# Graph transformer kernel: half of the stack loads and some small sums on GpSimd's side, a ones column for layer 2's denominators, longer and additional filler matmuls, and a new plan of the order

## The diff under test

1. The k half of the stack loads is issued from GpSimd (two steps `stack_load` of three transfers each), the q half stays with SyncE; each half has its own semaphores.
2. `split_rest`, `split_lo` and `add3` (the residual of layer 3, until now inside `pv3_out`) may be planned on VectorE or GpSimd. The new plan has 6 of the 8 split sums and 2 of the 3 `add3` on GpSimd.
3. `rel_masks` no longer has to come after the statistics of layer 0's second norm in the plan.
4. In layer 2 the row sums of exp come from a column of ones beside `wh` (product 129 columns wide), not from `accum_out` of exp; the reciprocal reads them from PSUM after the product.
5. `WARMING` goes from 7 to 10, and in graph 1's layer 3 fillers are put into every planned pause of TensorE, up to 0.25 us before its end.
6. `STARTS` and `ENGINES` are new. The last step of all was planned at 195.00 us and now is at 193.68; graph 1's first score was planned at 45.33 and now is at 43.87.

```diff
-    "split_rest": {VECTOR: 0.36}, "split_lo": {VECTOR: 0.36},
+    "split_rest": {VECTOR: 0.36, GPSIMD: 0.8}, "split_lo": {VECTOR: 0.36, GPSIMD: 0.8}, "add3": {VECTOR: 0.35, GPSIMD: 0.85},
-    "pv3_out": {VECTOR: 0.66}
+    "pv3_out": {VECTOR: 0.55}
+    "stack_load": {GPSIMD: 2.2},
-WARMING = 7
+WARMING = 10
+END_ROOM = 0.25
+END_STAGES = "h3", "targets3", "turn", "sum3", "pv3T"
...
+            for g in range(GROUPS):
+                add("stack_load", b, g, step, ("stack_load", b, g - 1) if g else None)
...
-            add("rel_masks", b, r, ("rel_masks", b, r - 1) if r else None, ("rel", 0, (r, PARTS - 1)) if b else last0, ("stats", b, (1, 0)))
+            add("rel_masks", b, r, ("rel_masks", b, r - 1) if r else None, ("rel", 0, (r, PARTS - 1)) if b else last0)
...
-                norm(b, 5, c // BLOCKS, *outs[-BLOCKS:])
+                norm(b, 5, c // BLOCKS, add("add3", b, c // BLOCKS, *outs[-BLOCKS:]))
...
-            if fill and gap > WARM_GAP and not turned and free_at > 0:
+            ending = b == BATCH - 1 and stage in END_STAGES and (stage != "turn" or n[0] == 3)
+            if ending:
+                bank_free = end["evac", turned[-2][1], turned[-2]] + HOP
+                fill = math.ceil((start[step] - max(free_at, bank_free) - END_ROOM) / WARM_COST)
+                if fill > 0:
+                    order.append((TENSOR, "warm", 0, (len(turned), fill)))
+            elif fill and gap > WARM_GAP and not turned and free_at > 0:
...
+        def split_rest(engine, b, half):
+            rows = chunks_of(half)
+            engine.wait_ge(y0_hi[b][half], 1)
+            if b:
+                engine.wait_ge(y0_lo[b - 1][half], 1)
+            engine.tensor_tensor(y0_rest[:, rows], y0[:, rows], y0_parts[:, 0, rows], ALU.subtract)\
+                .then_inc(y0_diff[b][half], 1)
...
+        def add3(engine, b, half):
+            rows = chunks_of(half)
+            for c in range(C)[rows]:
+                engine.wait_ge(*gat_taken(b, f"pv3T{c}"))
+            engine.tensor_tensor(t_s[b][:, rows], t_s[b][:, rows], y2[b][:, rows], ALU.add).then_inc(added3[b], 1)
...
             for g in range(GROUPS):
-                load_stack(sp, slice(g * G0, (g + 1) * G0), stack_loaded[g])
+                load_stack(sp, 0, g)
...
+            def stack_load_step(_b, g):
+                pool.wait_ge(parts_stored, 16 * 2 * 3)
+                load_stack(pool, 1, g)
...
+                for b in range(BATCH):
+                    nc.gpsimd.memset(wh[b][:, :, P:], 1.0).then_inc(augmented, 1)
...
-                    ins = nc.tensor.matmul(ps[:, 0:P], probsT[:, t % TURNED_DEEP, cj, :], wh[b][:, cj, :],
+                    ins = nc.tensor.matmul(ps[:, 0:P + 1], probsT[:, t % TURNED_DEEP, cj, :], wh[b][:, cj, :],
...
-                    col = den_column(tile)
+                    summed = {"accum_out": den[tile[1]][:, den_column(tile)]} if tile[0] == 3 else {}
...
-                dve.wait_ge(exp_done, NUMBER[2, b, 0, c] + 1)
-                link(nc.vector.reciprocal(rden[b][:, c:c + 1], den[b][:, c:c + 1]))
+                ps, read = gat_take(b, f"sum2{c}")
+                link(nc.vector.reciprocal(rden2[b][:, c:c + 1], ps[:, P:P + 1]))
```

More of the change, by code:

```diff
@@ L7 @@
+import math
 from contextlib import ExitStack
@@ L73 @@
     "down_out": {VECTOR: 0.45},
-    "split_rest": {VECTOR: 0.36}, "split_lo": {VECTOR: 0.36}, "rel_masks": {VECTOR: 0.6}, "relout_out": {VECTOR: 0.45},
+    "split_rest": {VECTOR: 0.36, GPSIMD: 0.8}, "split_lo": {VECTOR: 0.36, GPSIMD: 0.8}, "add3": {VECTOR: 0.35, GPSIMD: 0.85}, "rel_masks": {VECTOR: 0.6}, "relout_out": {VECTOR: 0.45},
     "masks": {VECTOR: 1.4}, "h3_out": {VECTOR: 0.52},
-    "pv2": {VECTOR: 0.5}, "pv3_out": {VECTOR: 0.66}, "block_stats": {VECTOR: 0.75}, "block_norm": {VECTOR: 0.27},
-    "rstd": {GPSIMD: 0.75}, "block_rstd": {GPSIMD: 0.65}, "residual0": {GPSIMD: 2.6},
+    "pv2": {VECTOR: 0.5}, "pv3_out": {VECTOR: 0.55}, "block_stats": {VECTOR: 0.75}, "block_norm": {VECTOR: 0.27},
+    "rstd": {GPSIMD: 0.75}, "block_rstd": {GPSIMD: 0.65}, "residual0": {GPSIMD: 2.6}, "stack_load": {GPSIMD: 2.2},
     "residual1": {GPSIMD: 0.7}, "residual2": {GPSIMD: 0.7}}
 HOP = 0.2
-WARMING = 7
+WARMING = 10
 HELD = 3
@@ L139, in all_needs @@
                 bank = masked0[bank_before(b * T0 + t)]
-                last_score = add("score", b, tile, last_score, bank, ("qk_lo", b, 1) if tile[2] % G0 == 0 else None)
+                last_score = add("score", b, tile, last_score, bank, ("stack_load", b, tile[2] // G0) if tile[2] % G0 == 0 else None)
             last_mask = add("mask", b, tile, last_score, last_mask, biased[tile[3]])
@@ L382 @@
 STARTS = [
[55 rows of a table removed]
[55 rows of a table added]
 ]
 ENGINES = (
-    "gvvvvtvtststsvtvtvtvstsvstsvstsvststtvstsvstsvstsvstvtstvstsvstsvstvvststtvstsvstsvstvvstststvstsvst"
-    "svstvvstvttvstsvstsvstsvstvtstvstsvstvvstsvststtvstvvstsvstsvstststvtstvvvgvgtstvtsttvvvgvvgvgsvsvtv"
-    "tstvvvgvgtstvtsttvvvgvvgvgsvsvvvvvttttttsttttttsttttttsttttttsttvvgvttvvgvvgtstststvtvsststvvsststvv"
-    "gvvsststvvsststvvgvtstvtstvtstststsvsstvvsstvvsstsvsstststvvsstsvsstvvsstvvsstvtstvvgvvsstsvsstvvsst"
-    "vvsstststvvsstsvsstsvsstvvsstvtstvvgvggvtsvsvtsvsvtvtvststvststvstvtvststtvststvststvststvstststvsts"
-    "tvststvststvststtvststvststvstvtvstststvststvststvstvtvststtvststvststvststvstvtstvstvtvststvststvst"
-    "vttvstvtvststvststvstststvtstvvvgvgtstststtvvvgvvgvgsvsvtvtstvvvgvgtstststtvvvgvvgvgsvsvvvvvttttttvt"
-    "tttttvttttttvttttttvttvvgvttvvgvvtstststvtvsstvtvvsstvtvvgvvsststvvsststvvgvtstvtstvttttsvsstvvsstvv"
-    "sstvvsstvtstvvsstvvsstvvsstvvsstvtstvvgvvsstvvsstvvsstvvsstvtstvvgvvsstvvsstvvsstsvsstststvvgv"
+    "gvvvvtstststsvtvtvtvstsvstsvstsvststtvstvvstsvstsvstststvstsvstsvstvvstvttvstsvstsvstsvstvtstvstsvst"
+    "svstsvstvttvstsvstsvstvvstststvstsvstsvstvvststtvstvvstsvstsvstststvtstvvvgvgtstststtvvvgvvgvgsgsgtv"
+    "tstvvvgvgtststvttvvvgvvgvgsgsgvvvvttttttsttttttvttttttvttttttsttvvgvttvvgvvgtstvtststvsststvvsststvv"
+    "gvvsststvvsststvvgvtstvtstvtstststsvsstvvsstvvsstsvsstststvvsstvvsstsvsstsvsstvtstvvvgvvsstsvsstvvss"
+    "tvvsstststvvsstsvsstvvsstsvsstvtstvgvgvggvtsvsvtsvsvggtvtvststvstvtvststvststtvstvtvstvtvststvststst"
+    "vststvststvststvstvttvststvststvststvstststvstvtvstvtvststvststtvststvststvststvstvtstvststvststvstv"
+    "tvststtvststvststvstvtvstststvtstvvvgvgtstststtvvvgvvgvgsgsgtvtstvvvgvgtstststtvvvgvvgvgsvsvvvvvtttt"
+    "ttvttttttsttttttvttttttvttvvgvttvvgvvtstvtstvtvsstvtvvsstvtvvgvvsststvvsststvvgvtstvtstvttttsvsstvvs"
+    "stvvsstvvsstvtstvvsstvvsstvvsstvvsstvtstvgvgvvsstvvsstvvsstvvsstvtstvvgvvsstvvsstvvsstsvsstststvvgv"
 )
@@ L475 @@
 VALUE = [("wv", P), ("bv", P)]
-STACK_LOADS = 2 * len(set(Q_PARTS))
+STACK_LOADS = len(set(Q_PARTS))
 PREP = [("wq", P), ("wk", P), ("bq", 1), ("bk", 1), ("w3", P), ("w2gT", P), ("a2", 2), ("a3", 2 * H3), ("b3c", 1)]
@@ L536, in build @@
         targets = [s.rearrange("p (h j) -> p h j", j=N) for s in (stack_f, wide_f)]
-        scratch = sb("scratch", [P, 5 * N])
+        scratch = sb("scratch", [P, 5 * N + C])
         qk_rest = scratch[:, 0:2 * N].rearrange("p (s i) -> p s i", s=2)
         parts = scratch[:, 2 * N:5 * N].bitcast(bf16).rearrange("p (s q i) -> p s q i", s=2, q=3)
-        gat_s = [scratch, sb("gat_s", [P, 5 * N])]
-        wh, h3, y2 = ([s[:, k * N:(k + 1) * N].rearrange("p (c d) -> p c d", c=C) for s in gat_s] for k in range(3))
-        y2T, pv3_s = ([s[:, k * N:(k + 1) * N] for s in gat_s] for k in (3, 4))
+        gat_s = [scratch, sb("gat_s", [P, 5 * N + C])]
+        wh = [s[:, 0:N + C].rearrange("p (c d) -> p c d", c=C) for s in gat_s]
+        h3, y2 = ([s[:, k * N + C:(k + 1) * N + C].rearrange("p (c d) -> p c d", c=C) for s in gat_s] for k in (1, 2))
+        y2T, pv3_s = ([s[:, k * N + C:(k + 1) * N + C] for s in gat_s] for k in (3, 4))
         bias0 = each("bias0_", [P, C, N], bf16)
@@ L550, in build @@
         probsT = sb("probsT", [P, TURNED_DEEP, C, P])
-        negmax, den = sb("negmax", [P, TILES0]), each("den_g", [P, T2 + T3])
-        rden0, rden = sb("rden0", [P, C, H0]), each("rden_g", [P, T2 + T3])
+        negmax, den = sb("negmax", [P, TILES0]), each("den_g", [P, T3])
+        rden0, rden = sb("rden0", [P, C, H0]), each("rden_g", [P, T3])
+        rden2 = each("rden2_", [P, T2])
         ctx_s = sb("ctx_s", [P, H0 // G0, N])
@@ L580, in build @@
         hi_ready, rest_ready, mid_ready, lo_ready = sem("hi_ready"), sem("rest_ready"), sem("mid_ready"), sem("lo_ready")
-        parts_stored, stack_loaded = sem("parts_stored"), [sem(f"stack_loaded{g}") for g in range(GROUPS)]
+        parts_stored, stack_loaded = sem("parts_stored"), [[sem(f"stack_loaded{side}{g}") for g in range(GROUPS)] for side in "qk"]
         ident_h_ready = sem("ident_h_ready")
@@ L594, in build @@
         y0_hi, y0_diff, y0_mid, y0_lo = by_half("y0_hi"), by_half("y0_diff"), by_half("y0_mid"), by_half("y0_lo")
-        stored = sem("stored")
```

(90 more changed lines are left out.)

## The program it belongs to

```python
# L0: transformer block, 8 heads of 16
allowed = (adj > 0) | (adj.T > 0) | eye
attn = softmax(where(allowed, (q * scale) @ k.T, -inf))
x1 = ln(x + (attn @ v) @ Wo.T + bo); y = ln(x1 + relu(x1 @ W1.T + b1) @ W2.T + b2)
x = ln(x + y)
# L1: relations
x = ln(x + sum((adj == r + 1) @ x @ weight[r] for r in range(4)) + bias)
# L2: graph attention, one head
Wh = x @ W
e = leaky_relu((Wh @ a1)[:, None] + (Wh @ a2)[None, :], 0.2)
x = ln(x + softmax(where(adj > 0, e, NEG_INF)) @ Wh)
# L3: graph attention, 4 heads of 32
h = x @ W.T + b
logits = leaky_relu(l_src[:, None] + l_dst[None, :], 0.2)      # per head
x = ln(x + concat(softmax(where(adj == 1, logits, NEG_INF)) @ h))
```

## The kernel as it stood

| | before |
|---|---|
| time, median of 3 runs | 202.17 us (202.0 to 203.23) |
| profiled execution, its own time | 201.15 us |
| its span, slowest core | 199.3 us (cores 198.6 to 199.3) |
| granted clock, mean of each core | 0.972 to 0.988 |
| PE busy | 177.4 us (89%) |
| DVE busy | 170.0 us (85%) |
| ACT busy | 154.6 us (78%) |
| POOL busy | 47.2 us (24%) |

### Profiler output for the unedited kernel

How to read it: one execution, slowest core, us unless ns; L and a number is a source line. 1 busy time by engine, 2 the same in 40 slices (tenths; PEclk the granted TensorE clock), 3 DMA queues, 4 the chain that set the end, 5 groups by cost and what they waited for, 6 DMA issues and landing times.

```text
span 199.3 us, 5243 instructions; the slowest of 8 cores (198.6 to 199.3 us)
## 1 busy us (share of the span) xinstructions
PE 177.4 (89%) x1787; PEld 130.4 (65%) x1787; DVE 170.0 (85%) x534; ACT 154.6 (78%) x321; POOL 47.2 (24%) x72
## 2 busy tenths in 40 slices
PE   6999999999999999999999998699998979367760
PEld 1546665777778888756697896464976858245530
DVE  0188999999898999995577999999998989999984
ACT  2159899989898988853565984079999999999950
POOL 7910099500201212130040143420020032000031
PEclk9999999999999999999999999999999999999995
DMA  4999812489500000000000000000000000000002
GB/s 115 188 172 177 236 53 89 101 141 213 180 2 3 0 3 0 5 2 3 0 2 3 0 0 5 0 0 3 2 0 5 0 3 0 0 26 7 0 3 79
DMA packets 7002, 9.07 MB, mean 46 GB/s; under 512 B 704, under 2 KB 5952, under 8 KB 6976
## 3 DMA queue, kind: packets, MB, share of 16 engines
q1 hardware_dynamic: 4352, 5.71, 11.7%
q0 software_dynamic: 2336, 2.63, 8.6%
q10 hardware_dynamic: 288, 0.39, 0.6%
HBM read 9.52 MB, written 1.31 MB: 54 GB/s over the span
## 4 chain that ended last, share of the span: by engine, by line
PE 63%; DVE 15%; issue 10%; ACT 8%; DMA 2%; POOL 1%; POOLq 0%; DVEq 0%; ACTq 0%
PE tr_ps L866 17%; PE work_ps L1002 10%; PE acc_ps L879 8%; PE work_ps L982 5%; PE scores_ps L911 4%; DVE masked L1340 4%; PE work_ps L971 3%; PE scores_ps L919 3%; DVE probsT L1346 2%; PE work_ps L834 2%; ACT probs L1140 2%; DMA xT_s<-xT_in 2%; DVE stats L1379 2%; ACT probs L1135 2%; ACT masked L1197 2%
## 5 line engine op out<-in xcount | busy, mean ns | idle before, releaser
L866 PE MATMUL tr_ps<-ident,probs 128*128 128x128 f32 x416 | 61.7, 279 | 8.6 <-ACT probs L1140 6.7
L866 PEld LDWEIGHTS tr_ps<-ident,probs 128*128 128x128 f32 x416 | 46.5, 141 | 27.0 <-ACT probs L1140 12.1
L1135 ACT ACTIVATE probs<-masked,negmax 128x512 f32<-128x512 f32 x64 | 44.0, 723 | 3.3 <-DVE negmax L1340 2.2
L765 POOL TENSOR_TENSOR rstd<-mv,half_neg 128x2 f32<-128x2 f32 x23 | 18.3, 796 | 104.9 <-DVE mv L1382 104.7
L1145 ACT ACTIVATE probsT<-tr_ps 128x512 f32<-128x512 f32 x64 | 36.9, 593 | 6.3 <-PE tr_ps L866 5.6
L1340 DVE CUSTOM_DVE_ANT_0 masked<-scores_ps,bias 128x512 f32<-128x512 f32 x46 | 30.6, 685 | 3.6 <-PE work_ps L911 1.2
L1346 DVE COPY probsT<-tr_ps 128x512 f32<-128x512 f32 x40 | 26.9, 684 | 5.5 <-PE tr_ps L866 5.3
L1140 ACT ACTIVATE probs<-masked 128x512 f32<-128x512 f32 x40 | 28.7, 719 | 0.2
L1002 PE MATMUL work_ps<-wide,y_parts 128*128 128x512 bf16 x96 | 23.3, 379 | 2.0 <-DVE y_parts L1471 1.0
L1197 ACT ACTIVATE masked<-masked,st 128x513 f32<-128x513 f32 x32 | 22.0, 721 | 0.3 <-DVE masked L1340 0.3
L879 PE MATMUL acc_ps<-probsT,V 128*32 128x128 f32 x512 | 16.9, 275 | 0.0
(11 more groups left out here) (223 smaller groups left out, 320.4 us busy)
## 6 DMA issues: line engine op xcount, KB each, us to landing
stack<-parts_d SPq DMA_DIRECT2D x8, 192.0 KB, 7.2
rest_s<-rest_w_in SPq DMA_DIRECT2D x1, 901.0 KB, 9.9
parts_d<-scratch SPq DMA_DIRECT2D x6, 128.0 KB, 1.7
more_s<-more_w_in SPq DMA_DIRECT2D x1, 578.0 KB, 8.3
adj_s<-adj_in POOLq DMA_DIRECT2D x1, 512.0 KB, 9.3
adjT_s<-adjT_in POOLq DMA_DIRECT2D x1, 512.0 KB, 13.9
x_s<-x_in SPq DMA_DIRECT2D x2, 256.0 KB, 9.0
stack<-parts_d SPq DMA_DIRECT2D x4, 128.0 KB, 7.8
```

Source lines behind the costliest of these rows:

```text
L765: nc.gpsimd.tensor_tensor(rstd[b][:, rows], mv[b][:, rows, 1], half_neg[:, rows], ALU.pow)\
L866: ins = nc.tensor.transpose(tr[t % 2][:, c * P:(c + 1) * P], probs[:, t % DEEP, c * P:(c + 1) * P], ident[:])
L1135: nc.scalar.activation(probs[:, t % DEEP, :], masked[:, t % DEEP, 0:N], ACT.Exp, bias=negmax[:, t:t + 1], scale=-1.0).then_inc(exp_done, 1)
```

## Measured

Slower: a run takes 1.0% more time than it did.

The changed kernel took 204.8 us (median of 4 runs, 203.93 to 219.46) beside 202.32 us for the kernel before (202.0 to 203.23). The ratio is 1.010, with a 95% interval of 1.0054 to 1.0146: it is slower by 1%, and outside the predicted range. One of the four runs (219.46 us) was a disturbed one and is not in the ratio. The profiled execution took 204.63 us.

What follows compares the result with a forecast made beforehand. The prediction took three engines to share the limit, with VectorE and ScalarE full where the end is set. It took 1.2 us off 202.17 for about 201.0 us, 8 times in 10 between 199.5 and 202.7.

Steps and rivals of the forecast that it cites:

- graph 1's scores hardly start as early as planned: I count nothing for them: Graph 1's first scores: k loads can't be issued before GpSimd ends its sums at 37.6 us, so no gain counted.
- GpSimd's queue: K loads of graph 1's stack: GpSimd can't issue them before it ends its sums at 37.6 us.
- the sums and the accumulator reads are worth 1.2 us: VectorE and ScalarE: removing residual sums and layer 2's accumulator reads, 2.5 us, gains 1.2 us if the new order balances it.
- The pieces: Removed: accumulator reads 1.7 us of ScalarE; split sums 2.5 us and residual sums 0.8 us of VectorE.
- 0.83 was assumed: Sums moved to GpSimd: about 0.83 us each, twice as long as on VectorE.
- the split sums were said to lie where VectorE isn't the limit: Split sums on the way to layer 1's products: VectorE isn't the limit there, so their 2.5 us buy little.
- fillers give nothing back while the clock already is 1.00: Fillers in the last stretch: no gain counted, as TensorE's granted clock is already 1.00.
- The way to the other side: GpSimd's sums and late k loads hold TensorE in layers 0 and 1, fillers delay transposes: 203 us; over 1% slower 0.11.

## Looking back

### Why the prediction was wrong

**The main cause.** The change made the kernel slower, 204.8 us beside 202.32 us, because the new order runs TensorE out of other work at about 45 us, up to 4.1 us before the stack (the stacked q and k of graph 1, loaded back from memory) has landed. When the stack was made to land early, by loads of SyncE from data that is there from the start, the same order took 199.01 us beside 201.86 us; the kernel before with the same early loads took 201.78 us beside 201.86. From a ratio of 0.986 to one of 1.010 is 0.024 of 202 us: the late stack costs about 4.8 us, and it turns a gain of 2.8 us into a loss. Against the same order with SyncE's loads at their right place (ratio 1.0091), which differs from the early ones only in what the loads read and when, it is 0.023, or 4.7 us.

**How a pause becomes that much.** One part is the wait itself. The other is the clock. In the changed kernel's profile the cores whose wait for the stack was 0.57, 1.33, 1.74 and 2.36 us had clock 1.00 from 50 to 55 us and ended at 197.3, 197.8, 198.3 and 199.2 us: later by about what they waited. Those that waited 2.92, 3.67, 3.85 and 4.12 us had 0.79, 0.81, 0.66 and 0.76 there, partly 1.2 GHz, and ended at 201.7 to 202.8 us, at least 2.5 us behind the last of the others. The two parts add up. A granted clock of 0.66 over 5 us is a loss of 1.7 us at full clock, and with the window from 45 to 50 us counted in, all four late cores lost 1.7 us in this way. With the stack early the cores ended at 196.8 us in the mean; that, plus a core's wait, plus its lost clock, gives every one of the eight ends within 0.5 us (for the slowest, 196.8 + 3.85 + 1.7 = 202.35, measured 202.8). The slowest of eight cores is what is timed, and in each of the three runs in the ratio it ended at 202.1 us or later. Why the stack lands 4 us later on one core than on another stays open; the loads went out only 1.0 us apart. In the Trainium skill, "TensorE: Matmul & The Clock Gate", section "What's actually happening", the idle state of TensorE is given as 1.2 GHz and the busy one as 2.4 GHz; these rows agree, with part of the five us at the lower level behind the long waits only.

**Step: "graph 1's scores hardly start as early as planned: I count nothing for them".** This step failed: the term put at nothing was a loss of about 4.8 us. Its first half was right: the first score, planned at 43.87 us, started at 45.5 to 49.5 us. But an order that has moved other work ahead in trust of an early start doesn't fall back to the old time when the start is late; it stands still. In the kernel before, TensorE waited 0.3 us or less for the stack, at 46.2 to 47.4 us. The old plan gave the transfers no time of their own, the new one only 2.2 us for GpSimd to issue them, and the old order merely happened to have work enough for TensorE meanwhile. The new plan has the first score 1.46 us sooner, and the last sum that the stores wait for at 32.40 instead of 31.00 us. In the traces of core 1 the first stack load went out at 36.3 instead of 35.2 us. Both ends of the gap moved towards each other.

**Step: GpSimd's queue.** The prediction held the k loads to be late by GpSimd's sums for adj, which end at 37.6 us in the kernel before. The new plan had moved these sums forward: they end at 34.6 to 36.7 us, after them GpSimd waited another 0.5 to 2.6 us for the stores, and its loads were issued from 36.1 to 37.2 us on. What the prediction didn't have is that more of the stack's second group of heads is then in flight beside the first, which the first score needs: the last load went out at 39.2 to 41.5 instead of 42.0 to 43.5 us, and the median from issue to landing went from 6.5 to 7.8 us to between 7.9 and 11.4 us. Holding the second group back until the first had landed gave 202.94 us beside 201.83 (1.0056, interval 1.0037 to 1.0074); all loads on SyncE gave 203.41 beside 201.83 (1.0091, interval 1.0057 to 1.0126), which can't be told from the changed kernel's 1.010 (1.0054 to 1.0146). In the old order, moving these loads alone, behind GpSimd's sums, cost 2.5% (207.11 beside 201.83 us). So the queue can do great harm, but in this change it is not what decides.

**Step: the sums and the accumulator reads are worth 1.2 us.** The sign was right and the size, for the change as a whole, too small: with the stack in time, and all its loads on SyncE, the change is worth 2.8 us. The pieces were sized well enough: ScalarE's accumulator reads fell from 40 to 32, and on GpSimd the split sums take 0.68 to 0.72 us and the residual sums 0.73 and 1.04 us, where 0.83 was assumed. One reading was doubtful: the split sums were said to lie where VectorE isn't the limit, but the row given for it is that of 90 to 100 us, and in the kernel before they run at 81 to 87 and at 123 to 132 us, where VectorE is busy for 9.79 and 9.45 us of ten (the third busy time of each row, after TensorE's matmuls and weight loads):

```profile
80.00:90.00 10.00, 9.90 (x85) 6.10 (x84) 9.79 (x32) 7.10 (x15) 2.40 (x3) 1.00 0.01 3
...
120.00:130.00 10.00, 7.52 (x51) 5.46 (x50) 9.45 (x38) 2.23 (x6) 4.47 (x5) 1.00 0.01 2
```

Left out was the new start of graph 1: with early loads its first score was at 44.95 us on core 0, against 46.85 us before. On that core the lead was 1.9 us there, 1.2 us where graph 1's last split of y0 begins (128.8 beside 130.0 us) and 2.4 us at the end (196.7 beside 199.1 us), so about half of it arises behind 130 us. How the 2.8 us divide between the earlier start, the moved work and the new order was not tried.

**Step: "fillers give nothing back while the clock already is 1.00".** Right for the time as far as it was measured, by rows of one core only. Another core of the kernel before had 0.66 from 170 to 180 us, and ended at 199.3 us like the one at 1.00. With all stack loads on SyncE, a core had 0.72 there without the new fillers and 1.00 with them, and the kernel took 203.62 and 203.41 us, both beside 201.83 us. In that stretch VectorE and ScalarE are nearly always busy (9.66 and 10.00 us of ten in the kernel before), so TensorE's clock isn't what sets the time.

**The way to the other side.** The prediction named as the strongest one that GpSimd's slower sums and late k loads hold TensorE, each by about a microsecond, and that fillers put off transposes, for 203 us in all; slower by over 1% had a chance of 0.11. Of its three parts one came true, and was larger: TensorE did stand still for the stack, for up to 4.1 us and not one, with neither the spread between cores nor the clock behind a longer pause in the forecast, and not by GpSimd's sums, which ended in time. The other two don't show: with GpSimd's slower sums in place and the stack early the kernel gained 2.8 us, and taking out the new fillers changed nothing beyond the noise.

### What to carry to other kernels

When a fixed order is planned anew, look for every transfer between its steps and ask how long the engine behind it has work without it; a plan that gives a transfer no time will use up the slack that the old order had by chance. Read the wait for such a transfer on every core, not on the slowest one before the change: a wait of 0.3 us there, on one core of eight, is a warning that the slack is used up. And test the order apart from its data's arrival: loads of the same size from data that is ready long before cost one edit, and here they split a loss of 1.0% into a gain of 1.4% and a wait of 2.4%.

### What the runs showed of the hardware

- Six loads of 1 MB in all, issued on two queues within 2 us, needed from 36.0 to 36.8 us until 45.7 to 47.7 us, about 10 us, with the second group's loads held back until they had landed. On core 0 of that run the share of the 16 DMA engines was 0.91 and 1.20 in the stretches from 38 to 42 us, 0.73 in the next, but 0.22 from 36 to 38 us and again from 44 to 46 us: they were full for less than half of the ten, and what the rest went on was not settled.
- The four cores of the changed kernel whose TensorE waited longest (2.92 to 4.12 us) had the lower clock in part of the time after work had resumed (granted clock 0.66 to 0.81 from 50 to 55 us), and each lost 1.7 us by it; the other four (0.57 to 2.36 us) stayed at 1.00.
- In the changed kernel a load costs GpSimd 0.53 us to issue and SyncE 0.58 to 0.61 us in the median of a core, so the second queue did save issue time (the last stack load went out at 39.2 to 41.5 us instead of 42.0 to 43.5 us). It bought nothing that was seen: with all loads on SyncE the time was the same within the noise (1.0091 beside 1.010), since what counts is when the first group lands.
- A stack load that SyncE issues in about 0.6 us as a rule took it up to 2.6 us in single cases, with one queue in use or two. With all loads on SyncE the long ones start between 39.5 and 43.3 us, and the share of the DMA engines from 40 to 45 us is 0.8 to 1.1.
